# A wait for the sort moved behind the routing, and one-hot tiles made on another engine

**Profiler page.** One profiled execution on the slowest core, in us unless ns is written; L12 is line 12 of the kernel. 1 busy time (PEld: TensorE's weight loads), 2 busy tenths in 40 slices (PEclk: granted clock), 3 DMA queues, 4 the chain that ended last, 5 costly groups with the idle time before them and its releaser, 6 DMA issues.

```text
span 3491.5 us, 58711 instructions
## 1 busy us (share of the span) xinstructions
PE 2734.1 (78%) x20286; PEld 2130.9 (61%) x20335; DVE 1807.4 (52%) x4715; ACT 916.4 (26%) x2203; POOL 2371.0 (68%) x1904
## 2 busy tenths in 40 slices
PE   2777752782989984996289999997989977775997
PEld 2455722572988984995278888885455444435565
DVE  7998568351665655553711112223434477754344
ACT  4665312031776430332401100002122000001221
POOL 5888888887788887665887777773057677770342
PEclk9766776686999975998699999998999999975999
DMA  8755322223678464777266563331258655656441
GB/s 326 199 154 134 38 1 0 20 4 65 187 203 216 102 145 99 245 250 211 18 158 185 204 215 131 131 112 37 79 180 270 226 164 160 194 95 169 106 131 56
DMA packets 317773, 490.47 MB, mean 140 GB/s; under 512 B 168121, under 2 KB 238599, under 8 KB 304156
## 3 DMA queue, kind: packets, MB, share of 16 engines
q1 hardware_dynamic: 147973, 309.60, 27.4%
q0 software_dynamic: 161216, 107.00, 19.1%
q10 hardware_dynamic: 8314, 70.40, 5.4%
HBM read 337.55 MB, written 148.77 MB: 139 GB/s over the span
## 4 chain that ended last, share of the span: by engine, by line
PE 28%; POOL 19%; issue 8%; DVE 7%; DMA 4%; SPq 3%; DVEq 1%; ACT 1%; POOLq 0%; ACTq 0%
POOL weight_cells L1401 10%; POOL slots_dram L2451 9%; PE f2m_pR L3286 5%; DVE X L1519 4%; PE g_acc L2550 4%; PE f1e_pH L2999 3%; PE f1e_pY L3022 3%; PE f3e_pH L3800 3%; PE f2m_pR L3258 3%; PE f3e_pY L3809 3%; DVE g3g_hot L1497 2%; DMA weight_cells<-added_weight,added_row 2%; PE f2m_pO L3269 2%; SPq L2512 1%; DMA g3a_got<-relations,g3g_idx 1%
## 5 line engine op out<-in xcount | busy, mean ns | idle before, releaser
L599 POOL DMA_INDIRECT count_cells<-cells_count,added_row x391 | 643.2, 1645 | 144.6 <-issue 115.6
L1401 POOL DMA_INDIRECT weight_cells<-added_weight,added_row x391 | 629.4, 1610 | 145.3 <-issue 116.1
L2550 PE MATMUL g_acc<-g_H,g_blocks 125*125 125x256 f32 x2500 | 556.4, 381 | 15.4 <-DMA g_blocks<-weight_cells 15.4
L2550 PEld LDWEIGHTS g_acc<-g_H,g_blocks 125*125 125x125 f32 x2500 | 466.6, 188 | 87.1 <-issue 10.9
L2451 POOL DMA_INDIRECT slots_dram<-sort_rec,sort_row x392 | 378.8, 966 | 135.4 <-issue 135.1
L3482 POOL DMA_INDIRECT g3a_got<-relations,sort_row x152 | 147.2, 969 | 221.1 <-ACTq L3319 158.3
L1471 POOL DMA_INDIRECT g3a_got<-relations,g3g_idx x232 | 229.0, 987 | 70.7 <-issue 60.6
L2619 DVE SCALAR_TENSOR_TENSOR g_tmp<-g_acc,dinv,g_b 125x256 f32<-125x256 f32 x50 | 24.2, 484 | 452.1 <-PE g_acc L2550 452.1
L2138 ACT CAST g_blocks<-g_blocks 128x3125 f16<-128x3125 uint16 x85 | 235.6, 2793 | 78.9 <-DMA g_blocks<-count_cells 78.7
L1519 DVE TENSOR_TENSOR X<-X,g3g_pp 125x256 f32 x440 | 185.2, 421 | 105.8 <-issue 40.9
L1490 PE MATMUL g3g_pp<-g3a_got,g3g_hot 128*125 128x256 f32 x560 | 177.8, 441 | 74.0 <-DVE X L1519 42.4
(11 more groups left out here) (792 smaller groups left out, 5523.4 us busy)
## 6 DMA issues: line engine op xcount, KB each, us to landing
g_blocks<-weight_cells SPq DMA_DIRECT2D x49, 1562.5 KB, 7.0
g_blocks<-count_cells SPq DMA_DIRECT2D x85, 781.2 KB, 8.9
weight_cells<-edges_stripe ACTq DMA_DIRECT2D x25, 1562.5 KB
f1e_w<-in_L_ffn_w SPq DMA_DIRECT2D x68, 512.0 KB, 5.1
relations<-f2m_ys ACTq DMA_DIRECT2D x25, 896.0 KB
f_w<-in_L_ffn_w SPq DMA_DIRECT2D x16, 1024.0 KB, 8.5
g3g_back<-spill SPq DMA_DIRECT2D x30, 512.0 KB, 4.2
relations<-zeros SPq DMA_DIRECT2D x15, 1000.0 KB
```

Of the source, the lines that this page charges most:

```text
L599: pool.indirect_dma_start(out=rows, out_offset=bass.IndirectOffsetOnAxis(ap=g.cell_row[:, t:t + 1], axis=0), in_=g.cell_count[:, t:t + 1], ...
L1401: pool.indirect_dma_start(out=rows, out_offset=bass.IndirectOffsetOnAxis(ap=g.cell_row[:, t:t + 1], axis=0), in_=g.cell_weight[:, t:t + 1] ...
L2550: last = nc.tensor.matmul(acc[0:P, i % 3, 0:D], blocks[0:P, i % BLOCKS, tile * P:(tile + 1) * P], H[p][0:P, tile, :], start=(t == 0), stop ...
```

**Timings so far.**

| what | value |
|---|---|
| median of 3 runs | 3494.83 us |
| profiled execution: its time, and its span | 3493.34 us, 3491.5 us |
| TensorE, VectorE, ScalarE, GpSimd busy | 2734.1, 1807.4, 916.4, 2371.0 us |
| last scatter begins | 2396.15 us |
| first statistics of the mixture | 2421.35 us |
| first one-hot tiles, last matmul of the aggregation begins | 2784.92 us, 3147.28 us |
| granted TensorE clock, 2380 to 2405 us, 2405 to 2410 us, 2410 to 2420 us | 0.50, 0.81, 1.00 |

**Computes.**

```
# layer 2, feed-forward: x is the normed node table
all_out = experts_mlp(x, eW1, eb1, eW2, eb2, eW3, eb3)     # 4 experts, 256-128-64-256
shared = shared_mlp(x, sW1, sb1, sW2, sb2, sW3, sb3)
gates = softmax(x @ gW + gb)
topv, topi = top_k(gates, 2)
out = shared + sum(take(all_out, topi) * softmax(topv))
# layer 3, graph part
h_all = einsum('ni,roi->rno', node_repr, weight)           # 8 relations
msgs = h_all[edge_types, src]                              # 50000 rows of 256
out = segment_sum(msgs, dst, num_segments=3125) + bias
```

**Modification.** In the mixture, the two waits of VectorE for the scatters move from ahead of `routing.choose` to the first `bn_stats`, the first write over `sort.rec`. In the aggregation, the one-hot tiles are no longer made by VectorE, one comparison for four tiles, five groups ahead; ScalarE makes them as relu(1 - |slot - i|), four operations for the distance and four for the tile with a drain behind each four, as far ahead as the ring of 32 tiles allows.

```diff
-    BANKS, AHEAD = 8, 20
+    BANKS = 8
...
-        hot = sb("hot", [128, HOTS, P])
+        hot, away = sb("hot", [128, HOTS, P]), sb("away", [128, QUAD, P])
...
+        def one_hots(act, n):
+
+            t = turns[n // QUAD] * QUAD
+            for k in range(QUAD):
+                nc.scalar.activation(away[:, k, :], g.iota[:, 0:P], ACT.Abs, bias=g.slots[:, t + k, 1:2], scale=-1.0)
+            act.drain()
+            for k in range(QUAD):
+                last = nc.scalar.activation(hot[:, (n + k) % HOTS, :], away[:, k, :], ACT.Relu, bias=g.ones[:, 0:1], scale=-1.0)
+            last.then_inc(hot_ready, 1)
+            act.drain()
+
         @block.scalar
         def _(act):
             nc.scalar.copy(idx[:, :], g.slots[:, 0:ST, ahead.FIELD]).then_inc(staged, 1)
+            for n in range(0, ST, QUAD):
+                if n >= HOTS:
+                    act.wait_ge(multiplied, (n - HOTS + QUAD) // 2)
+                one_hots(act, n)
...
-        def one_hots(n):
-
-            t = turns[n // QUAD] * QUAD
-            nc.vector.tensor_tensor(hot[:, n % HOTS:n % HOTS + QUAD, :], wide(g.iota[:, 0:P], 128, QUAD, P),
-                                    g.slots[:, t:t + QUAD, 1:2].broadcast_to([128, QUAD, P]), ALU.is_equal).then_inc(hot_ready, 1)
-
         @block.vector
         def _(dve):
-            for n in range(0, AHEAD, QUAD):
-                one_hots(n)
             for n in range(ST):
                 if n % QUAD == 0:
                     keys = load_keys(nc, mybir.EngineType.DVE, g.kmap, turns[n // QUAD] * QUAD, QUAD, T)
-                    if n + AHEAD < ST:
-                        done = n + AHEAD + QUAD - HOTS
-                        if done > 0:
-                            dve.wait_ge(multiplied, done // 2)
-                        one_hots(n + AHEAD)
...
                     dve.drain()
+                    if n == 0:
+                        for k in range(2):
+                            dve.wait_ge(sort.scattered[k], 16 * AT_ONCE * len(range(k, ET // AT_ONCE, 2)))
                     nc.vector.bn_stats(st[0:P, n, :], g.X[0:P, n, :])
...
             nc.vector.memset(h2e[H2:H2 + 1, :, :], 1.0).then_inc(set1, 1)
-            for k in range(2):
-                dve.wait_ge(sort.scattered[k], 16 * AT_ONCE * len(range(k, ET // AT_ONCE, 2)))
             routing.choose(dve)
```

**Outcome.** Change in run time: -0.63%.

The changed kernel took 3473.51 us (median of 5 runs, 3468.13 to 3476.15), the kernel before 3494.83 us in the runs beside it: a ratio of 0.9937, 95% interval 0.9923 to 0.9952. It is faster, as forecast, but by 21.3 us instead of 8.3 us, and outside the range.

What follows compares the result with a forecast made beforehand. TensorE, almost without pause up to layer 3's table, then GpSimd's saturated gathers were taken to set the time. Only the wait counted: 3494.8 - 8.3 = 3486.5 us, range 3482 to 3493.

Steps and rivals of the forecast that it cites:

- the moved wait: Start of layer 2's mixture: VectorE no longer waits 8.27 us for the last scatter before the routing; 8.3 us off the path.
- nothing from the one-hot tiles: Layer 3's aggregation: VectorE gets rid of 110 operations, 75.5 us, but the time does not fall.
- The saturation: Layer 3's aggregation: GpSimd's gathers follow each other with only 0.3 us between them, so their queue is full.
- The wait for the scatter: Start of layer 2's mixture: VectorE waits 8.27 us though the routing doesn't need the scatter; the whole wait counted, 8.3 us.
- TensorE's 8.35 us of standing still: Start of layer 2's mixture: TensorE idles 8.35 us between its first transposes and the next, because of VectorE's wait.
- The clock's ramp: Start of layer 2's mixture: granted clock 0.50, rising some 6 us after TensorE resumes; same ramp expected, only earlier.
- ScalarE's pace: Layer 3's aggregation: eight operations per group, 2.2 to 3.0 us, and two drains, under 3.3 us, so ScalarE keeps up.
- The way to 3507 us by ScalarE's pace: Layer 3's aggregation: ScalarE needs 3.5 us per group, 385 us instead of 365; chance of slower 0.08.
- No table was loaded: ScalarE in layer 3's aggregation: abs and relu are in every set, so no table loads should come between.

**Why the prediction was too small.**

The forecast was 3486.5 us, a gain of 8.3 us from the moved wait and nothing from the one-hot tiles. The measured time is 3473.51 us, a ratio of 0.9937 (0.9923 to 0.9952).

**The main cause of the gain that was missed.** VectorE's one-hot comparisons (0.68 us each) read two SBUF tensors, and all 34 gathers of GpSimd that began 0.09 to 0.55 us into one ended 0.81 to 0.83 us after it instead of taking their usual 0.946 us. The gathers follow each other with only 0.3 us between them, so these delays lay on the path: 35 long gathers, 11.7 us, in a stretch of 272 gathers that shrank from 350.50 to 338.67 us. With VectorE still making the tiles but reading one input from PSUM, that stretch took 338.73 us and the kernel 3473.36 us, the time of the changed kernel. With the two-input comparisons put back beside ScalarE's tiles, their results unused, the stretch took 352.38 us and the kernel 3490.91 us. It isn't VectorE's activity as such either: in the kernel before, 28 gathers began 0.09 to 0.29 us into its additions with one input in PSUM, and none took over 0.95 us, while 21 of 21 gathers and scatters that began well inside its other operations with both inputs in SBUF were long. What the change removes is the two-input SBUF read on VectorE during the gathers; that ScalarE took over the work is one way to remove it.

**The step that failed.** The prediction said that taking 75.5 us of one-hot comparisons off VectorE is "no gain" because the queue of gathers is saturated. The saturation was right: between gathers there were 0.3 us before and after, and the idle time of GpSimd before 232 of them changed from 70.7 to 70.6 us. The conclusion was the wrong one: the term that it put at nothing measured 11.8 us in the stretch of the gathers. It took the duration of a gather as fixed and asked only whether VectorE made GpSimd wait. A saturated queue passes on every lengthening of its members, and the page before had the sign of one: a mean of 987 ns over 232 gathers, where the median is 946. The difference of 41 ns times 232 is 9.5 us, and could be read before the change.

**What held.** The wait for the scatter was worth about what was counted. Moved alone it gave 3487.52 us, a ratio of 0.9982 (0.9972 to 0.9992), 6.5 us by the medians (2.8 to 9.8 us by the interval), and TensorE's 8.35 us of standing still became 0.47 us. At its new place the wait took nothing: the first statistics came at 2413.67 us, as forecast near 2413. The clock's ramp was the same, only earlier: the granted clock rose from 0.50 to 1.00 6.5 us after TensorE's first transposes, at 2398.2 us, and before the change 6.7 us after TensorE had resumed, at 2406.9 us. The wait's length differs from one execution to the next; with the wait left in and only the tiles moved it was 13.22 us in the profiled execution instead of 8.27.

**ScalarE's pace.** Eight operations per group of four tiles were estimated at 2.2 to 3.0 us plus two drains. The trace has four operations in 1.27 us, and with the drain the next four begin 1.34 us after the start of the first four: 2.7 us per group, under the 3.3 us that the stage allows. The profile calls one operation 388 ns, but four follow each other in 1.27 us, so they overlap. The way to 3507 us by ScalarE's pace did not happen. No table was loaded between the two functions, as the Trainium skill (ScalarE: Activation LUTs, on table sets) has it: both functions ran 440 times, and the trace has no table load between 2500 and 3165 us.

**What partly cancelled.** In the profiled executions the stretch from the mixture's first transpose to the first gather after the table shrank by 6.1 us, not by 8. After the change the granted clock was 0.70 between 2565 and 2575 us, with 6.9 us at the lower of the two levels (1.2 GHz); the same part of the kernel before ran at 1.00, and TensorE does the work of this stretch. With the wait moved alone the clock stayed at 1.00 there and the stretch shrank by 7.4 us. The fall is in the traces of all three kernels in which ScalarE makes the one-hot tiles and in none of the three in which VectorE makes them, although the tiles come 200 us later. There is one trace of each, and why the level fell isn't settled.

**What stays open.** The two parts alone give 6.5 and 9.4 us by the medians, 15.9 together, and the whole change 21.3 us. The ratios multiply to 0.9949, within the interval of the whole change, so nothing need be left over; a small gain from the two together can't be excluded. From the last gather to the end it took 356.5 us before and 355.0 us after; no run was made for these 1.4 us.

**What to carry to other kernels.**

When an engine's queue is saturated, look at the spread of its instructions' durations, not only at its waits: a mean well above the median (987 against 946 ns here) is time on the path that no view of waits shows. Look then for what another engine runs at the starts of the long ones. While GpSimd issues a chain of indirect DMAs, a VectorE operation with two SBUF inputs costs it time whenever a gather begins well inside it; one input from PSUM, or the operation on ScalarE, gave the same 12 us back.

**What the hardware showed that was not expected.**

A gather of GpSimd that begins 0.09 to 0.55 us into a two-input comparison of VectorE (0.68 us) ends 0.81 to 0.83 us after the comparison, wherever in it the gather began (34 of 34), and takes 0.99 to 1.39 us instead of 0.946. One that begins 0.61 us or more into it takes its usual time (12 of 12): 0.82 us after the comparison's end is then earlier than its own 0.946 us. Operations in a row add up: the gather that began 0.22 us into the first of five additions with both inputs in SBUF took 2.35 us. The other way round, a comparison that begins within 0.03 us of a gather takes 0.71 to 0.73 us instead of 0.68 (28 of 28), although it began up to 0.02 us ahead of the gather. Where the comparison begins 0.05 us or more after the gather, neither is touched (51 of 51: 0.68 us, and 0.94 to 0.95 us). The gather thus needs the shared way only briefly, near its beginning. This isn't the lock for the whole of GpSimd's instruction that the Trainium skill (SBUF — State Buffer, on the two separate sides) describes: for indirect gathers the measurement shows that GpSimd puts the comparison off by 0.03 to 0.05 us, and that VectorE holds the gather for the rest of the comparison.

Two SBUF inputs are enough, but they are not the only case. With the column numbers read from PSUM, a scatter in layer 2 that began 0.16 us into a normalization (`TENSOR_SCALAR XN<-X,f2g_mv,f2g_rstd`, 0.41 us, one SBUF table into another) took 1.08 us instead of 0.96 and ended 0.83 us after it. In the kernel before, 3 of 7 scatters and gathers that began 0.06 us or more into a normalization, and 0.15 us or more before its end, were held off in this way and 4 were not; no run here says what decides it.
